# Attention scores over 64 rotary dims: keys made per head pair, high and low parts stacked on the partitions

## The edit

The scores are now taken over the 64 rotary dims. A head pair's keys, W_kr of both heads side by side (128 columns) times `kvT`, are one split product per chunk. It gives both heads' `k_r`, one in each half of the partitions. ScalarE writes the high part to the head's own half of `kr`, VectorE the low part to the other half. The query weights W_qr are laid twice side by side, so that `qc` holds `q_r` in both halves, and the two matmuls `q_hi` x `kr` and `q_lo` x `kr` make up high-high, high-low and also low-high and low-low. Two of a pair's four key chunks are made in each of the two heads ahead of it, in the first and in the last stage, through `item_bank`; a batch's first pair is made at its start. The folding of W_qr with W_kr, its store and its copies are gone. To make room the exponentials have one buffer instead of two, `wq_in` shares the place of `wq_lo`, `straight` that of `qr_lo` and of `x_next`, and the key tables are loaded again in each batch.

```diff
+WK = D + 2 * CQ
+LK = L + 1
 OUT_STAGE = (2, 2, 3, 3)
 
-
...
-    with eng.Fori(1, H // 2 - 1) as i:
-        for p in (0, 1):
-            step(Place(None, n0 + i * 2 + p, p, first))
+        step(Place(h, n0 + h, h % 2, 0, first, b=b))
+    with eng.Fori(0, (H - 4) // 4) as i:
+        for h in range(2, 6):
...
+    kr = [[sb(f"kr{two}_{p}", [P, LK], F32R) for p in (0, 1)] for two in (0, 1)]
...
-    e32 = [sb(f"e32_{p}", [P, L + 1]) for p in (0, 1)]
+    e32 = sb("e32", [P, LK])
...
+            def load_keys(h, before):
+                if before is not None:
+                    sp.wait_ge(wk_lo, before)
+                sp.dma_start(wk_in[:], one(w_first, h)[:, WK:WK + C]).then_inc(wk_loaded, 16)
+
...
+            def keys_low(n, p):
+
+                pool.wait_ge(wk_hi, n + 1)
+                low(wk[p][1][:], wk_in[:], wk[p][0][:]).then_inc(wk_lo, 1)
...
+            def keys(n, p, c, bank):
+
+                if c == 0:
+                    pe.wait_ge(wk_lo, n + 1)
+                lo, width, _ = CHUNKS[c]
+                split_product(bank[:, 0:width], [w[:] for w in wk[p]], [k[:, lo:lo + width] for k in kvT],
+                              True, True).then_inc(kr_ready, 1)
+
+            def keys_between(at, i):
+
+                n = at.n + 1
+                if i == 0:
+                    pe.wait_ge(wk_lo, n + 1)
+                    pe.wait_ge(qc_lo, n)
+                else:
+                    pe.wait_ge(rope_mult, n * 3 + 3)
+                lo, width, _ = CHUNKS[2 * at.p + i]
+                split_product(item_bank[:, 0:width], [w[:] for w in wk[1 - at.p]],
+                              [k[:, lo:lo + width] for k in kvT], True, True).then_inc(kr_ready, 1)
+
+            def keys_taken(at, i):
+
+                pe.wait_ge(kr_lo, (at.n + 2 - at.p) * 4 + (4 * at.p + 2 * i + 2))
 
...
                 lo, width, _ = CHUNKS[c]
                 if t == 0 and c == 0:
                     pe.wait_ge(qc_lo, at.n + 1)
+                    if at.p == 0:
+                        pe.wait_ge(kr_lo, at.n * 4 + 8)
                 if t > 0 or at.h != 0:
 
                     pe.wait_ge(exp_done, at.n * 16 + (4 * t + c - 3))
+
                 q = [w[:, t * P:(t + 1) * P] for w in qc[at.p]]
-                split_product(score_bank[:, c, 0:width], q, [k[:, lo:lo + width] for k in kvT], True, True).then_inc(scores_ready, 1)
+                k = kr[at.two][at.p][:, lo:lo + width]
+                nc.tensor.matmul(score_bank[:, c, 0:width], q[0], k, start=True, stop=False)
+                nc.tensor.matmul(score_bank[:, c, 0:width], q[1], k, start=False, stop=True).then_inc(scores_ready, 1)
...
-            def fold_score(n, bank):
-
-                pe.wait_ge(score_loaded, n * 16 + 16)
-                for m in range(QT):
-                    mm = nc.tensor.matmul(bank[:, m * P:(m + 1) * P], score_in[:, m * P:(m + 1) * P],
-                                          score_in[:, CQ:CQ + C], start=True, stop=True)
-                mm.then_inc(made_g, 1)
...
                             scores(at, t, c)
                         if t == 1 and c == 1 and at.fold and at.has(0) and at.has(-1):
                             pe.wait_ge(copied_o, n)
-                        if t == 2 and c == 0 and at.fold and at.has(2):
-                            pe.wait_ge(copied_g, n + 3)
                         if t > 0 and at.has(0):
                             turn(n, at.h, t - 1, c, outputs_before(n, t, c, at.has(-1)))
                         if t == 0 and at.has(-1):
                             turn(n - 1, None, ST - 1, c, outputs_before(n, 0, c, at.has(-2)))
+                        if at.has(2) and (t, c) in KEYS_AT:
+                            keys_between(at, KEYS_AT.index((t, c)))
                     if t == 0:
                         if at.has(-1):
                             context(n - 1, 0, 2)
                             if at.fold:
                                 fold_output(n - 1)
                         if at.has(1):
+                            if at.has(2):
+                                keys_taken(at, 0)
...
                     if t == 1:
                         if at.has(1):
                             chain_b(n + 1, 0)
-                        if at.has(2) and at.fold:
-                            pe.wait_ge(e_lo, n * 16 + 3)
-                            fold_score(n + 2, turn_bank[0][:].rearrange("p k c -> p (k c)"))
...
                     if t == 3:
                         if at.has(1):
+                            if at.has(2):
+                                keys_taken(at, 1)
                             chain_c(n + 1)
...
                 chain_a(n0)
-                if first:
-                    fold_score(0, ctx_bank)
                 turn_inputs(b, first, 4)
-                for m in range(QT):
-                    chain_b(n0, m)
-                    turn_inputs(b, first, m + 5)
+                chain_b(n0, 0)
+                turn_inputs(b, first, 5)
+                chain_b(n0, 1)
+                turn_inputs(b, first, 6)
+                chain_b(n0, 2)
+                if not first:
+                    pe.wait_ge(exp_done, n0 * 16)
+                pe.wait_ge(pro_lo, b * 8 + 6)
+                keys(n0, 0, 0, score_bank[:, 0])
+                keys(n0, 0, 1, score_bank[:, 1])
+                pe.wait_ge(pro_lo, b * 8 + 7)
+                keys(n0, 0, 2, score_bank[:, 2])
+                turn_inputs(b, first, 7)
                 chain_c(n0)
-                if first:
-                    pe.wait_ge(copied_g, 1)
-                    fold_score(1, ctx_bank)
                 pe.wait_ge(pro_lo, b * 8 + 8)
+                keys(n0, 0, 3, score_bank[:, 3])
                 heads_of(pe, b, head, first, last)
...
+            def key_weights_hi(n, p):
+                act.wait_ge(wk_loaded, n * 16 + 16)
+                hi(wk[p][0][:], wk_in[:]).then_inc(wk_hi, 1)
+
+            def keys_hi(n, two, c, bank):
+                act.wait_ge(kr_ready, n * 2 + (c + 1))
+                lo, width, _ = CHUNKS[c]
+                for p in (0, 1):
+                    own = slice(p * R, (p + 1) * R)
+                    hi(kr[two][p][own, lo:lo + width], bank[own, 0:width]).then_inc(kr_hi, 1)
+
...
+                        if at.has(2) and (t, g) in KEYS_AT:
+                            keys_hi(n + (2 - at.p), 1 - at.two, 2 * at.p + KEYS_AT.index((t, g)), item_bank)
...
                     if at.has(0):
                         act.wait_ge(nmax_ready, n * 4 + (t + 1))
+                        if not (isinstance(n, int) and n == 0 and t == 0):
+
+                            act.wait_ge(e_turned, n * 16 + 4 * t)
                         for c, (lo, _, width) in enumerate(CHUNKS):
-                            nc.scalar.activation(e32[t % 2][:, lo:lo + width], score_bank[:, c, 0:width], ACT.Exp,
+                            nc.scalar.activation(e32[:, lo:lo + width], score_bank[:, c, 0:width], ACT.Exp,
...
                 chain_hi(n0, 0)
                 chain_hi(n0, 1)
+                for c in range(3):
+                    keys_hi(n0, 0, c, score_bank[:, c])
                 inputs_hi(b, 7)
                 chain_hi(n0, 2)
                 hi(kvl[0][:], kv_r[:]).then_inc(kv_hi, 1)
                 act.wait_ge(qc_ready, n0 + 1)
                 hi(qc[0][0][:], item_bank[:]).then_inc(qc_hi, 1)
+                keys_hi(n0, 0, 3, score_bank[:, 3])
                 act.wait_ge(kv_lo, b + 1)
                 heads_of(act, b, head, first, last)
...
-            def copy_g(n, bank):
-                dve.wait_ge(made_g, n + 1)
-                if not (isinstance(n, int) and n == 0):
-                    dve.wait_ge(wr_lo, n)
-                    dve.wait_ge(g_stored, n * 16)
-                nc.vector.tensor_copy(wr_in[:, CQ:2 * CQ], bank[:, 0:CQ]).then_inc(copied_g, 1)
+            def keys_lo(n, two, c, bank):
+                lo, width, _ = CHUNKS[c]
+                for p in (0, 1):
+                    own, other = slice(p * R, (p + 1) * R), slice((1 - p) * R, (2 - p) * R)
+                    dve.wait_ge(kr_hi, n * 4 + (2 * c + p + 1))
+                    low(kr[two][p][other, lo:lo + width], bank[own, 0:width],
+                        kr[two][p][own, lo:lo + width]).then_inc(kr_lo, 1)
...
+                        if at.has(2) and (t, c) in KEYS_AT:
+                            keys_lo(n + (2 - at.p), 1 - at.two, 2 * at.p + KEYS_AT.index((t, c)), item_bank)
...
+    twice = lambda w: np.concatenate([w, w], axis=-1)
+    qr = twice(a["L0_xattn_W_qr"][:, order, :]).reshape(H, QT, P, 2 * R).transpose(0, 2, 1, 3).reshape(H, P, CQ)
+
+    kr = a["L0_xattn_W_kr"]
+    of = np.r_[0, np.arange(1, H) + np.arange(1, H) % 2, 0][:H] % H
+    a_pair = np.concatenate([kr[of], kr[of + 1]], axis=2)
+    w_first = np.concatenate([wq, a["L0_xattn_w_kc_q"][:, :, order], qr, a_pair], axis=2)
     wo = a["L0_xattn_Wo"].reshape(D, H, K).transpose(1, 2, 0)
...
```

(168 more changed lines are left out.)

96 lines of the change are left out of this document (33 added, 63 removed).

## The computation

```python
# B, S, L = 4, 512, 1601; D, H, K = 512, 16, 128; latent keys C = 128, latent queries CQ = 384, R = 64
q_hk  = (layernorm(x) @ Wq.T).reshape(B, S, H, K)
q_big = rope(einsum('bshk,hkq->bshq', q_hk, w_kc_q))        # 384 wide
kv_r  = rope(kv_c)                                          # 128 wide, shared by all heads
q_r   = einsum('bshq,hqr->bhsr', q_big, W_qr)               # 64 wide
k_r   = einsum('bld,hdr->bhlr', kv_r, W_kr)                 # 64 wide
attn  = softmax(einsum('bhsr,bhlr->bhsl', q_r, k_r))
ctx_c = einsum('bhsl,bld->bhsd', attn, kv_r)
x = x + einsum('bhsd,hkd->bshk', ctx_c, w_kc_kv).reshape(B, S, H * K) @ Wo.T
x = x + ffn(layernorm(x))                                   # router, 8 experts, projection, rms norm
```

## Baseline

| | |
|---|---|
| time, median of 3 runs | 2880.59 us (2879.26 to 2883.45) |
| span of the profiled execution | 2876.9 us |
| busy: TensorE, VectorE, ScalarE, GpSimd | 2734.5 us (95%), 2094.3 (73%), 1702.7 (59%), 812.1 (28%) |
| one steady head, 1000.0 to 1035.5 us: TensorE, VectorE, ScalarE busy | 35.31 us, 26.98, 23.24 of 35.50 |
| in that head, length on TensorE of the four stages' score-and-turn part | 3.84 us (from 1000.27), 3.72 (1009.13), 3.84 (1017.19), 3.73 (1027.08) |
| start of the second batch, 640 to 670 us: TensorE busy, granted clock | 19.55 of 30.00 us, 0.73 |
| folding of W_qr with W_kr (line 451), first batch alone: TensorE | 96 matmuls recorded, 0.29 us each |
| granted TensorE clock, mean of the span | 0.982 |

### One profiled run, no edit

The page is one execution under the profiler, slowest core; times in us unless marked ns, Lnnn a source line. Parts: engine busy times, 40 slices in busy tenths (PEclk is TensorE's granted clock), DMA queues, the critical chain, the costliest instruction groups (busy, mean ns, idle before and its releaser), DMA issues. The chain is left out here.

```text
span 2876.9 us, 50846 instructions
## 1 busy us (share of the span) xinstructions
PE 2734.5 (95%) x16308; PEld 2344.0 (81%) x16308; DVE 2094.3 (73%) x4258; ACT 1702.7 (59%) x4063; POOL 812.1 (28%) x632
## 2 busy tenths in 40 slices
PE   5999999988999999979999999799999997999997
PEld 4888888877888888858888888588888886788886
DVE  6777777776777777767777777677777776767765
ACT  4666666655666666646666666466666666434443
POOL 2333333322333333123333332233333330111111
PEclk9999999999999999989999999899999999999999
DMA  3111111020000000110100001100000005001000
GB/s 103 39 39 38 38 38 35 26 72 30 27 26 26 26 26 22 44 42 27 32 26 26 26 26 46 39 28 26 26 26 26 26 13 202 20 28 33 29 26 26
DMA packets 58217, 106.08 MB, mean 37 GB/s; under 512 B 6404, under 2 KB 29192, under 8 KB 56456
## 3 DMA queue, kind: packets, MB, share of 16 engines
q1 hardware_dynamic: 54984, 92.26, 10.0%
q0 software_dynamic: 2560, 8.39, 0.9%
q10 hardware_dynamic: 576, 4.19, 0.4%
HBM read 89.09 MB, written 15.73 MB: 36 GB/s over the span
## 5 line engine op out<-in xcount | busy, mean ns | idle before, releaser
L594 ACT ACTIVATE eT_hi<-turn_bank 128x512 fp32r<-128x512 f32 (+1 forms) x1024 | 528.9, 518 | 393.2 <-PE turn_bank L444 373.3
L726 DVE TENSOR_TENSOR eT_lo<-turn_bank,eT_hi 128x512 fp32r<-128x512 f32 (+1 forms) x1024 | 596.0, 583 | 76.4 <-ACT eT_hi L594 76.4
L658 ACT ACTIVATE e<-score_bank,nmax 128x402 f32<-128x402 f32 (+1 forms) x1024 | 595.1, 598 | 91.3 <-DVE nmax L844 84.3
L837 DVE TENSOR_REDUCE mx<-score_bank 128x1 f32<-128x402 f32 (+1 forms) x1024 | 578.5, 566 | 57.6 <-PE score_bank L391 57.6
L444 PE MATMUL turn_bank<-ident,e 128*128 128x128 f32 (+1 forms) x3328 | 547.8, 278 | 15.6 <-DVE eT_lo L726 12.3
L444 PEld LDWEIGHTS turn_bank<-ident,e 128*128 128x128 f32 (+1 forms) x3328 | 395.3, 140 | 147.0 <-issue 67.6
L389 PE MATMUL score_bank<-kvT_hi,qc_hi 128*128 128x402 f32 (+1 forms) x1024 | 420.3, 410 | 8.3 <-DVE qc_lo L726 5.2
L391 PE MATMUL score_bank<-kvT_hi,qc_lo 128*128 128x402 f32 (+1 forms) x1024 | 354.0, 346 | 0.0
L390 PE MATMUL score_bank<-kvT_lo,qc_hi 128*128 128x402 f32 (+1 forms) x1024 | 353.4, 345 | 0.0
L336 POOL TENSOR_TENSOR wo_lo<-wo_in,wo_hi 128x512 fp32r<-128x512 f32 x64 | 83.9, 1311 | 809.2 <-ACT wo_hi L594 809.2
L336 POOL TENSOR_TENSOR qr_lo<-straight,qr_hi 128x512 fp32r<-128x512 f32 x188 | 240.6, 1294 | 249.3 <-ACT qr_hi L594 249.3
(11 more groups left out here) (165 smaller groups left out, 5026.9 us busy)
## 6 DMA issues: line engine op xcount, KB each, us to landing
wq_in<-in_w_first SPq DMA_DIRECT2D x64, 256.0 KB, 2.6
wr_in<-in_w_first SPq DMA_DIRECT2D x64, 192.0 KB, 2.4
wo_in<-wo_scratch SPq DMA_DIRECT2D x48, 256.0 KB, 2.7
wr_in<-g_scratch SPq DMA_DIRECT2D x48, 192.0 KB, 2.4
early_ew<-in_expert_w SPq DMA_DIRECT2D x8, 1024.0 KB, 16.1
fold_in<-in_w_fold SPq DMA_DIRECT2D x16, 320.0 KB, 3.1
x_next<-in_x SPq DMA_DIRECT2D x4, 1024.0 KB, 6.1
wo_scratch<-wo_in SPq DMA_DIRECT2D x16, 256.0 KB, 2.1
```

Source lines behind the costliest of these rows:

```text
L594: return nc.scalar.activation(out, in_, ACT.Copy)
L658: nc.scalar.activation(e32[t % 2][:, lo:lo + width], score_bank[:, c, 0:width], ACT.Exp, bias=nmax[:, at.p, t:t + 1], accum_out=sums[:, at ...
L726: return nc.vector.tensor_tensor(out, full, f32(high), ALU.subtract)
L837: nc.vector.tensor_reduce(mx[:, c:c + 1], score_bank[:, c, 0:width], AX.X, ALU.max).then_inc(max_part, 1)
```

## Timing with the edit

The kernel now needs 4.6% more time.

The changed kernel takes 3016.32 us (3011.63 to 3019.19), the kernel before 2882.02 us in the same comparison: ratio 1.0463, 95% interval 1.0449 to 1.0478, so 4.6% slower, 134 us.

The account below looks back on a forecast made before the run. The prediction took turns 2 and 3 waiting for eT_lo, with VectorE at its own pace, to bound the stages, not TensorE's work. Terms +13, +16 and -19 summed to about +10 us: 2890 us, range 2815 to 2915.

Parts of the forecast that it names:

- net +0.2 us per head: Steady heads: three stages save 0.4 us together, the last stage's query chain starts some 0.6 later; +13 us in all.
- dropped score matmuls: Only one removed product (0.19 us) precedes the eT_lo chain, others become waits; three stages shorten 0.05 to 0.2 us, 0.4 together.
- the one place where TensorE waits for the key passes directly: Last stage: the q_r chain must wait for two half-height key passes, 0.5 us each, and starts some 0.6 us later.
- the fold: First batch: six fold matmuls and a copy TensorE waits for go per head, at most some 1.2 us; -19 us.
- The batch starts: Four batch starts: eight more passes each on ScalarE and VectorE, partly hidden, +4 us each, +16 us.
- The rival: Turns 2 and 3 have more slack, key wait hides: most of 110 us arrives, about 2790 us; faster given 0.36.

## Review

### Why the prediction was wrong

It said 2890 us, 2815 to 2915; the kernel took 3016. The direction was the likeliest one given, the size was far off; and since the largest cost was not in the sum, the right direction owes something to luck.

- **Main cause.** The split of the new keys into high and low parts (two passes each on ScalarE and VectorE per chunk) stands in the middle of a head's first and last stage, in front of the row maximum and of the query chain. With the passes of both stages cut to two columns and the rest kept (the scores then read the keys of the batch's first pair), the kernel took 2912.5 us and not 3016.3: 104 of the 134 us. It is two waits that add up: cut in the first stage alone the passes gave back 62 us, in the last stage alone 44.
- **The step that failed** is the sum "net +0.2 us per head"; it was +1.73 (34.66 to 36.39). It took 0.4 us off for dropped score matmuls and added 0.6 us for the one place where TensorE waits for the key passes directly, the last stage. For the passes of the first stage it had no term. In a steady head TensorE shows no wait for them there, since the context matmuls come between; but VectorE runs in its fixed order: its two passes and the wait ahead of them push `nmax`, the row maximum, back by 1.4 us, hence the four exponentials (by 1.0), hence `qk_hi`, which ScalarE does behind them, hence `qk_lo` and VectorE's first reduce of the next stage, and there turn 2 waits 1.65 us for `eT_lo`. The second stage went from 9.90 to 10.97 us, and back to 10.00 with the first stage's passes cut.
- **In the first batch** the same passes cost in the first stage itself (9.22 to 10.59 us, and 9.63 with the passes cut), at the matmul that makes the output weights and waits for the last `eT_lo`: 18 us over thirteen heads, more than the 17 us that the dropped fold gave back one stage later. The prediction counted only the fold, at -19, which was right.
- **The wait of the query chain for the keys** was foreseen and too small: 0.6 us forecast, 0.94 measured (3.84 to 4.78 us into the last stage), 1.0 with the whole stage. A half-height pass of 402 columns took 0.57 us on VectorE; the forecast had 0.5, where its own working by width gives 0.54.
- **ScalarE's share.** With VectorE's key passes alone cut short the kernel gained 67 us; the other 37 of the 104 came only with ScalarE's cut too. VectorE's next reduce stands behind a pass that waits for ScalarE's (0.15 and 0.37 us of idle time in the stretch looked at), so `nmax` came 6.17 us into the first stage, where it was 6.66 with all passes and 5.71 with none (medians). ScalarE's passes alone were not cut in any run.
- **That the dropped score matmuls would mostly turn into waits** was right, and it is why nothing pays for the split. With the third product left out of the kernel before, and nothing added, it took 2852.0 against 2880.7 us: 29 us, where 1024 matmuls at 0.19 us are some 190. The stages gained 0.19, 0.01, 0.19 and 0.04 us; the forecast of 0.4 per head (three stages, 0.05 to 0.2 each) fits.
- **The longer loop body** was not in the sum at all. Four heads in a body and not two, in the kernel before and with nothing else changed, cost 17.5 us, most of it at the jump back, where eight stages are 1.1 to 2.2 us longer; in the kernel after the same eight are 1.2 to 2.4 us longer.
- **The batch starts** were forecast at +16 us for four; the first scores come 6.6 us later, and the three later starts take 14.8 us more, 21 in all. The first heads of the batches take another 12 us more, of which 3.5 are left with the passes of both stages cut. At the start of the second batch the granted clock is 0.50 in the first 4 us of scores (from 699.87), where the kernel before had 1.00 (from 668.57).
- **The rival** forecast, 2790 us if the turns had slack, needs the 0.19 us of each dropped matmul to come back. The 29 us with one product of three left out, and nothing added, exclude it.

These costs were measured in different runs and overlap in part, so they are no closed account.

The Trainium skill, Perfetto Trace Analysis, section Optimization Strategies (under Optimizing DMA Performance), says that when the matmul engine idles for other engines, one is to optimize those that block the critical path. The 104 us that cutting the passes of VectorE and ScalarE gave back agree with it, and the runs go a step further: in the kernel before TensorE was busy 35.31 of 35.50 us in a steady head, so it showed no such wait, and cutting its matmuls alone still gave 29 of 190 us. The busy share hides short waits, since the records of matmuls overlap: turn 2 at 1029.74 starts 0.30 us after the matmul ahead of it (1029.44), where the pace is 0.19, and no idle time stands beside it.

The falls of the granted clock from 1.00 to 0.50 in six stages of the kernel after cost 1.5 us each, 9 us in all. They follow the 1.64 us wait at turn 2, are there with the last stage's passes cut (five), and are gone with the first stage's cut, so they belong to the 62 us. What stays open is why the clock fell after six of the 39 waits and not after the others. Nor was a split of the keys at another place in the order tried.

### What to carry to other kernels

A busy share of 99% doesn't say that an engine's work sets the time: line its instructions up with what feeds them, and ask of each matmul taken away whether the next wait ends any earlier. Price an added pass on an in-order engine by everything that stands behind it on that engine, and follow that to the next stage, not only by who waits for the pass itself. And count as a cost of its own what a change does to the loop body, and to a batch's start.

### What the runs showed of the hardware

- A pass over half the partitions is no cheaper: VectorE took 0.69 us for the product `turned_q` over 64x512 and 0.68 over 128x512 (medians of the kernel after), and 0.57 for a key pass over 64x402. ScalarE took 0.50 us for 64x402 and 0.60 for 128x512 (0.47 by width). So two passes over the two halves of a tile, 1.18 us on VectorE, cost about twice what one pass over all partitions would (0.53 us, an estimate by width from 0.68 for 512 columns).
- A loop body twice as long raised the instruction fetches of queue 8 from 54 to 149 packets and made the eight stages that end at the jump back 1.1 to 2.2 us longer; the whole kernel took 17.5 us more than 2880, while the median of every stage stayed within 0.02 us. With two heads in the body there were no such pauses.
- The granted TensorE clock fell to 0.50, the level of 1.2 GHz, inside otherwise steady work, behind a wait of 1.64 us of TensorE: from 854.58 to 857.99 us matmuls of 512 columns started 0.42 us apart and not 0.23, and the stage took 12.46 us and not 10.97. It did so behind six of 39 such waits, and stayed at 1.00 behind the others.
